# Expert slots of a one-core transformer block: from blocks of 128 to pairs of blocks of 64

**Profile.** One profiled execution on the slowest core, in us unless ns is written; L12 is line 12 of the kernel. 1 busy time (PEld: TensorE's weight loads), 2 busy tenths in 40 slices (PEclk: granted clock), 3 DMA queues, 4 the chain that ended last, 5 costly groups with the idle time before them and its releaser, 6 DMA issues.

```text
span 215.0 us, 4716 instructions
## 1 busy us (share of the span) xinstructions
PE 192.9 (90%) x1558; PEld 164.5 (77%) x1558; DVE 108.3 (50%) x433; ACT 81.3 (38%) x275; POOL 91.4 (42%) x113
## 2 busy tenths in 40 slices
PE   7998798799987988878759799999999999999993
PEld 5896585456765856657544489999999999999982
DVE  5006275845445486565757046777777823100143
ACT  2007435698575774675120332322222222322100
POOL 8973000375583765876374003222223322435200
PEclk9999699999999999999958999999999999999999
DMA  6980015599999930101124885678778777651232
GB/s 174 394 191 22 0 34 143 79 225 221 192 166 336 422 124 18 40 0 40 37 68 96 226 231 160 149 163 172 154 175 189 169 161 152 152 130 18 26 98 85
DMA packets 18441, 30.28 MB, mean 141 GB/s; under 512 B 1703, under 2 KB 14969, under 8 KB 17906
## 3 DMA queue, kind: packets, MB, share of 16 engines
q1 hardware_dynamic: 15650, 27.57, 48.9%
q0 software_dynamic: 2768, 2.41, 8.0%
HBM read 22.03 MB, written 7.93 MB: 139 GB/s over the span
## 4 chain that ended last, share of the span: by engine, by line
PE 68%; DVE 10%; issue 7%; ACT 6%; POOL 4%; DMA 2%; SPq 1%; DVEq 0%; ACTq 0%; POOLq 0%
PE ps L1302 15%; PE ps L1289 11%; PE ps L1290 11%; PE ps L1187 4%; PE ps L1042 3%; ACT Eb L655 3%; PE ps L1122 3%; PE ps L1170 3%; POOL Eb L544 2%; PE ps L1032 2%; DVE mx L807 2%; PE ps L1094 2%; PE ps L1141 2%; PE ps L1095 2%; PE ps L1278 2%
## 5 line engine op out<-in xcount | busy, mean ns | idle before, releaser
L597 POOL DMA_INDIRECT sums<-mid,slot_row x15 | 23.6, 1572 | 59.5 <-DVE mid L978 46.4
L1289 PE MATMUL ps<-XT,early 128*128 128x128 f32 x204 | 39.6, 276 | 0.6 <-ACT XT L733 0.6
L1290 PE MATMUL ps<-XT,early 128*128 128x128 f32 x204 | 39.4, 275 | 0.0
L739 ACT ACTIVATE mid<-ps 128x384 f32<-128x384 f32 x34 | 16.7, 491 | 57.7 <-PE ps L1290 57.7
L1302 PE MATMUL ps<-early,mid 128*128 x204 | 36.0, 326 | 0.0
L544 POOL TENSOR_TENSOR Eb<-Eb,rs 128x400 f32<-128x400 f32 (+2 forms) x23 | 20.2, 879 | 37.0 <-DVE rs L834 36.8
L1302 PEld LDWEIGHTS ps<-early,mid 128*128 128x128 f32 x204 | 32.8, 190 | 0.0
L1289 PEld LDWEIGHTS ps<-XT,early 128*128 128x128 f32 x204 | 31.0, 192 | 1.0 <-issue 1.0
L1290 PEld LDWEIGHTS ps<-XT,early 128*128 128x128 f32 x204 | 31.0, 192 | 0.0
L978 DVE TENSOR_SCALAR mid<-ps,mid 128x192 f32<-128x192 f32 x17 | 7.1, 418 | 31.6 <-PE ps L1302 28.7
L655 ACT ACTIVATE Eb<-ps,mx 128x100 f32<-128x100 f32 (+1 forms) x60 | 19.8, 344 | 5.9 <-DVE mx L807 3.0
(11 more groups left out here) (192 smaller groups left out, 349.0 us busy)
## 6 DMA issues: line engine op xcount, KB each, us to landing
early<-in_w SPq DMA_DIRECT2D x17, 576.0 KB
early<-in_w SPq DMA_DIRECT2D x4, 1152.0 KB, 17.0
slots_in<-zero SPq DMA_DIRECT2D x1, 3977.0 KB, 24.4
pT<-in_patches SPq DMA_DIRECT2D x6, 392.0 KB, 6.9
mid<-slots_in SPq DMA_DIRECT2D x17, 97.0 KB, 3.5
vrep<-values SPq DMA_DIRECT2D x2, 384.0 KB
wsb<-in_weights SPq DMA_DIRECT2D x1, 720.0 KB
wsb<-in_weights SPq DMA_DIRECT2D x1, 438.8 KB
```

What stands on the lines that cost most here:

```text
L597: pool.indirect_dma_start(out=sums, out_offset=bass.IndirectOffsetOnAxis(ap=slot_row[:, b:b + 1], axis=0), in_=ysb[:, b % 3, :], in_offset ...
L739: act.activation(hT[:, b % 2, 3 * n:3 * n + 3, :], ps[:, 2 * (b % 2) + n, 0:3 * P].rearrange("p (f m) -> p f m", f=3), ACT.Gelu_apprx_tanh ...
L1289: pe.matmul(o, W1[:, w, 0, P * f:P * f + P], XT[:, b % 2, 0, :], start=True, stop=False)
L1290: ins = pe.matmul(o, W1[:, w, 1, P * f:P * f + P], XT[:, b % 2, 1, :], start=False, stop=True)
```

**Starting point.**

| | before |
|---|---|
| median of the runs | 216.86 us |
| the profiled execution: time, span | 216.84 us, 215.0 us |
| PE busy over the span | 192.9 us (90%) |
| PE weight loads (PEld) busy | 164.5 us (77%) |
| DVE, ACT, POOL busy | 108.3, 81.3, 91.4 us |
| DMA share and rate in 150 to 170 us | 0.77, 164 GB/s |
| PE busy and granted clock in 150 to 170 us | 20.00 of 20 us, 1.00 |
| expert stage (first `hidden` to the end) | from 122.5 us |

**Computes.**

```python
B, N, D, E, F, K = (2, 512, 192, 8, 768, 2)
logits = x @ gate_w + gate_b
probs = jax.nn.softmax(logits, axis=-1)
topv, topi = jax.lax.top_k(probs, K)
topv = topv / jnp.sum(topv, axis=-1, keepdims=True)
comb = jnp.sum(topv[..., None] * jax.nn.one_hot(topi, E, dtype=x.dtype), axis=2)
h = jax.nn.gelu(jnp.einsum('bnd,edf->bnef', x, w1) + b1)
y = jnp.einsum('bnef,efd->bned', h, w2) + b2
ffn_out = jnp.einsum('bne,bned->bnd', comb, y)
...
return ffn_out + bk_scale * spec_out
```

**Patch.** Blocks are of 64 slots now, at most 26, and a step takes two of them (possibly of two experts), so there are 13 steps. In the first product, each block of 64 is multiplied by its own expert's W1, so there are 24 products with 64 moving columns a step. In the second, the two blocks use the two halves of the stationary columns and of the output partitions. Only one W2 is addressed by register; ScalarE copies the second block's W2 to a buffer. Each step loads two W1, each with its bias as a 97th row in one DMA. The indirect DMA adds the two halves of a step into two accumulators in DRAM, which are summed at the end. The transposes go to one PSUM bank and follow `hidden`, and the output is written from two queues.

```diff
-    NB = (2 * N - E) // P + E
+    NHB = (2 * N - E) // HP + E
+    NB = -(-NHB // 2)
...
             def load_w1(b):
 
                 w = b % NW
-                e = nc.sync.value_load(ebi[0:1, b:b + 1], min_val=0, max_val=E - 1)
+                es = [nc.sync.value_load(ebi[0:1, 2 * b + k:2 * b + k + 1], min_val=0, max_val=E - 1) for k in range(2)]
                 if b >= NW:
                     sp.wait_ge(s_h1, 2 * (b - NW + 1))
-                sp.dma_start(W1[0:H, w, :, :], w1[bass.DynSlice(e, 1)].rearrange("e p (a f) -> p (e a) f", a=2)).then_inc(s_w1[w], 16)
-                sp.dma_start(W1[H:H + 1, w, 1, :], b1[bass.DynSlice(e, 1)]).then_inc(s_w1[w], 16)
+                for k in range(2):
+                    sp.dma_start(W1[0:H + 1, w, k, :, :], w1[bass.DynSlice(es[k], 1)].rearrange("e p (a f) -> p (e a) f", a=2)).then_inc(s_w1[w], 16)
...
+                for k in range(2):
+                    sp.dma_start(xg[HP * k:HP * k + HP, b, :], xs_halves[bass.DynSlice(rows_[k], 1)].rearrange("b p n -> p (b n)")).then_inc(s_xg[b % 4], 16)
...
+            def copy_w2(b):
+
+                e = nc.scalar.value_load(ebi[0:1, 2 * b + 1:2 * b + 2], min_val=0, max_val=E - 1)
+                if b >= 2:
+                    act.wait_ge(s_y, 2 * (b - 1))
+                act.activation(W2B[:, b % 2, :, :], W2[:, bass.DynSlice(e, 1), :, :].rearrange("p e m n -> p (e m) n"), ACT.Copy).then_inc(s_w2b, 1)
...
             for b in range(NB):
...
+                gelu(b, 0)
+                if b + 1 < NB:
+                    copy_rows(b + 1)
+                gelu(b, 1)
+                copy_w2(b)
...
                 for f in range(FM):
-                    o = ps[:, 2 * (b % 2) + f // 3, P * (f % 3):P * (f % 3) + P]
-                    pe.matmul(o, W1[:, w, 0, P * f:P * f + P], XT[:, b % 2, 0, :], start=True, stop=False)
-                    ins = pe.matmul(o, W1[:, w, 1, P * f:P * f + P], XT[:, b % 2, 1, :], start=False, stop=True)
+                    for k in range(2):
+                        o = ps[:, 2 * (b % 2) + f // 3, P * (f % 3) + HP * k:P * (f % 3) + HP * k + HP]
+                        pe.matmul(o, W1[0:H, w, k, 0, P * f:P * f + P], XT[0:H, b % 2, 0, HP * k:HP * k + HP], start=True, stop=False)
+                        ins = pe.matmul(o, W1[0:H + 1, w, k, 1, P * f:P * f + P], XT[0:H + 1, b % 2, 1, HP * k:HP * k + HP], start=False, stop=True)
                     if f % 3 == 2:
                         ins.then_inc(s_h1, 1)
...
-                    ins = pe.matmul(o, hT[:, b % 2, f, :], W2[:, bass.DynSlice(e, 1), f, :].rearrange("p e n -> p (e n)"), start=(f == 0), stop=(f == FM - 1))
-                ins.then_inc(s_y, 1)
+                    one = pe.matmul(ps[0:HP, 4 + b % 2, 0:D], hT[:, b % 2, f, 0:HP], W2[:, bass.DynSlice(e, 1), f, :].rearrange("p e n -> p (e n)"),
+                                    start=(f == 0), stop=(f == FM - 1))
+                    two = pe.matmul(ps[HP:P, 4 + b % 2, 0:D], hT[:, b % 2, f, HP:P], W2B[:, b % 2, f, :], start=(f == 0), stop=(f == FM - 1))
+                one.then_inc(s_y, 1)
+                two.then_inc(s_y, 1)
...
             for b in range(NB):
+                hidden(b)
                 if b + 1 < NB:
                     spread(b + 1)
-                hidden(b)
                 if b == 0:
                     turn_shares()
...
+                if b == NB - 1:
+                    spectral(0, T - 1)
                 if b >= 1:
-                    outputs(b - 1)
-            spectral()
-            for k in range(len(LAST) - 1):
+                    outputs(b - 1, e)
+                e = output_expert(b)
+            spectral(T - 1, T)
+            outputs(NB - 1, e)
+            for k in range(len(LAST)):
                 picked(k)
-            outputs(NB - 1)
-            picked(len(LAST) - 1)
```

More of the change, by code:

```diff
@@ L14, with vit_block @@
 P = 128
[L17 to L22, removed]
+CONSTS = (("ident", 128), ("headmask", 6), ("vmask", 192), ("iota", 8), ("blocks_from", 10), ("through", 64),
+          ("block", 26), ("before", 128), ("alternate", 37),
+          ("token", 5), ("dummy", 1), ("column", 128), ("half_rows", 1))
+def vit_block(nc, patches, places, weights_in, biases_in, memory, w1, w2, b2, out_w, out_b, bk_scale, consts, out):
     B, S, D = out.shape
@@ L28, in vit_block @@
     M = memory.shape[0]
-    E, F = b1.shape
+    E, F = w1.shape[0], w1.shape[2] // 2
     H = D // 2
@@ L33, in vit_block @@
     ROWS = [min(P, N - P * t) for t in range(T)]
-    NB = (2 * N - E) // P + E
+    HP = P // 2
+    NHB = (2 * N - E) // HP + E
+    NB = -(-NHB // 2)
+    assert NHB % 2 == 0
     DS = D + 2
     NW = 3
-    HP = P // 2
     FM = F // P
@@ L65, in vit_block @@
         vmask = const("vmask")
-        early = sb("early", [P, NW * 2 * F + E * FM * D])
+        early = sb("early", [P, NW * 4 * F + E * FM * D])
         pT = sb("pT", [P, CK, N + D])
-        sel = sb("sel", [S + 1, N + D])
         h = sb("h", [P, T, D])
@@ L104, in vit_block @@
         mT = sb("mT", [P, 2, M])
-        mkd = sb("mkd", [P, 2, HH, M])
+        mkd = pT[:, :, :].rearrange("p c n -> p (c n)")[:, 2 * T * DS:2 * T * DS + 2 * HH * M].rearrange("p (a j n) -> p a j n", a=2, j=HH)
         mvz = sb("mvz", [P, NH, 32])
@@ L108, in vit_block, with after_attention @@
         Eb = sb("Eb", [P, NE_, 512])
+        later = [0]
+        def after_attention(parts, n):
+            c = later[0]
+            later[0] += n
+            assert later[0] <= NE_ * 512
+            return Eb[:, :, :].rearrange("p k n -> p (k n)")[0:parts, c:c + n]
         mx = sb("mx", [P, NE_, NH])
@@ L115, in vit_block @@
         a1T = sb("a1T", [P, 2, N])
-        th = sb("th", [H, 2, 2, P])
+        XT = sb("XT", [P, 2, 2, P])
+        th = XT[0:H]
         df = sb("df", [H, 2, 2, P])
         fT = sb("fT", [P, 2, N])
+        sel = fT[0:S + 1, :, :].rearrange("p a n -> p (a n)")[:, 0:N + D]
         m8 = sb("m8", [P, T, 8])
@@ L129, in vit_block @@
         assert T * P == 5 * P
-        cmp5 = sb("cmp5", [P, E, T])
+        cmp5 = after_attention(P, E * 2 * T).rearrange("p (a n) -> p a n", n=2 * T)
         nblk = sb("nblk", [P, E])
-        cmp8 = sb("cmp8", [P, E, E])
+        cmp8 = after_attention(P, E * E).rearrange("p (a n) -> p a n", n=E)
         base = sb("base", [P, E])
         cend = sb("cend", [P, E])
[L135 to L138, removed]
+        cmpb = after_attention(1, NHB * E).rearrange("p (a n) -> p a n", n=E)
+        ebf = sb("ebf", [1, NHB])
+        ebi = sb("ebi", [1, NHB], I32)
+        gapb = after_attention(1, NHB * E).rearrange("p (a n) -> p a n", n=E)
         gap = sb("gap", [1, E])
-        row_f = sb("row_f", [1, NB])
-        row_i = sb("row_i", [1, NB], I32)
+        row_f = sb("row_f", [1, NHB])
+        row_i = sb("row_i", [1, NHB], I32)
         sl3 = sb("sl3", [P, 2, E])
@@ L148, in vit_block @@
         asg = sb("asg", [2 * B, S])
-        dre = sb("dre", [2 * B, S, 2])
+        dre = after_attention(2 * B, S * 2).rearrange("p (a n) -> p a n", n=2)
         dsq = sb("dsq", [2 * B, 2])
@@ L153, in vit_block @@
         one32 = sb("one32", [2 * B, 1])
-        bw = sb("bw", [B, S, 2])
-        z = sb("z", [B, S, 2])
-        zz = sb("zz", [B, S, 2])
+        bw = after_attention(B, S * 2).rearrange("p (a n) -> p a n", n=2)
+        z = after_attention(B, S * 2).rearrange("p (a n) -> p a n", n=2)
+        zz = after_attention(B, S * 2).rearrange("p (a n) -> p a n", n=2)
         zn = sb("zn", [B, S])
         zr = sb("zr", [B, S])
-        ft = sb("ft", [B, 2, S])
+        ft = after_attention(B, 2 * S).rearrange("p (a n) -> p a n", n=S)
         R = E + 3
@@ L164, in vit_block @@
         bk = sb("bk", [R, D])
-        W1 = early[:, 0:NW * 2 * F].rearrange("p (w a f) -> p w a f", w=NW, a=2)
-        W2 = early[:, NW * 2 * F:].rearrange("p (e m n) -> p e m n", e=E, m=FM)
-        XT = sb("XT", [P, 2, 2, P])
+        W1 = early[:, 0:NW * 4 * F].rearrange("p (w k a f) -> p w k a f", w=NW, k=2, a=2)
+        W2 = early[:, NW * 4 * F:].rearrange("p (e m n) -> p e m n", e=E, m=FM)
+        W2B = vrep[:, :, :].rearrange("p b n -> p (b n)")[:, 0:2 * FM * D].rearrange("p (k m n) -> p k m n", k=2, m=FM)
         spare = mid[:, NB * DS:]
@@ L170, in vit_block @@
         ysb = spare[:, 2 * FM * P:2 * FM * P + 3 * D].rearrange("p (k n) -> p k n", k=3)
+        acc2 = spare[:, 2 * FM * P + (3 + T) * D:2 * FM * P + (3 + 2 * T) * D].rearrange("p (t n) -> p t n", t=T)
         acc = spare[:, 2 * FM * P + 3 * D:2 * FM * P + (3 + T) * D].rearrange("p (t n) -> p t n", t=T)
@@ L177, in vit_block @@
         vrev = pT[0:1, :, :].rearrange("p c n -> p (c n)")[:, used + N:used + 2 * N]
+        table = sb("table", [1, 1])
         slot_dummy = sb("slot_dummy", [P, NB])
@@ L184, in vit_block @@
         xs_rows = xs_dram.rearrange("b p n -> (b p) n")
-        sums = nc.dram_tensor("sums", [1 + N + P, D], F32).ap()
-        FIN_BANK = (2, 3, 6, 7, 4 + (NB - 2) % 2)
```

(150 more changed lines are left out.)

**Predicted.** TensorE was taken to bound the expert stage: 216.9 us before, plus 15.4 us for 13 steps of 7.53 us against seventeen blocks of 4.85 us, plus 2 us of later start, gave 234 us, range 226 to 243.

**After the run.** The changed kernel takes 740.66 us (median; 737.97 to 741.84), and the kernel before, in the same runs, 218.25 us: 3.42 times as long, with an interval of 3.41 to 3.44.

What follows compares the result with a forecast made beforehand.

Steps and rivals of the forecast that it cites:

- The added loads run beside TensorE: Expert stage: the added loads run beside TensorE; the DMA share, 0.77 at 164 GB/s, rises to perhaps 0.9.
- A product with 64 columns takes 0.223 us like one with 128: First products: the weight load, still 128 columns wide, sets the pace; 24 x 0.223 = 5.35 us a step.
- The granted clock stays at 1.00: Expert stage: TensorE's granted clock, 1.00 from 150 to 170 us before the change, was carried over without a term.
- A step is 7.53 us, and 13 of them 97.9 us; the stage starts 2 us later: Expert stage: 13 steps cost 15.4 us more than seventeen blocks; first tokens behind two W1 add about 2 us.
- The two blocks' second products run side by side in two column tiles: Second products: two column tiles run side by side, so a step's second products stay near 1.96 us.
- ScalarE's copy of W2 and the two accumulators stay off the path: Expert stage: the W2 copy on ScalarE and the two accumulators run beside TensorE, adding nothing to the sum.
- The way to the other side: First products at 0.12 us, loads setting 6.5 us a step: about 217 us, or 203; chance within 2% 0.08, faster 0.05.

**Why the prediction was wrong.**

The forecast was 234 us; 740.7 us were measured. The main cause is the shape of one DMA: W1 with its bias row in 97 rows. Each such load of 582 KB took 22.8 us, and 13 steps wait for two each. With nothing changed but 15 rows of zeros added to the load, 112 in all, the kernel took 268.0 us, so 472.7 us of the 740.7 hang on the row count. With 106 rows it took 476.2 us, and the kernel before with 97 rows alone, and none of the rest of the change, 541.5 us instead of 216.7. A row of W1 is one DMA packet. In mid-stage, one of these packets was under way at a time with 97 rows, two with 106, and mostly sixteen with 112; the rates of all DMA were 31 GB/s with 97 rows and 60 GB/s with 106.

The Trainium skill, "DMA: Bandwidth & Descriptors", section "Why a DMA increments its semaphore by 16 and not by 1", says that a DMA is spread over the largest number of engines up to 16 that divides, on both its sides, the size of the slowest dimension that is not of size 1. By that rule 97 rows go to 1 engine, 106 to 2, and 96 and 112 to 16. The runs agree: one and two packets of W1 at a time, DMA shares of 0.10 and 0.18, and times of 740.7 and 476.2 us for 97 and 106 rows; 269.2 and 268.0 us for 96 and 112.

Point by point:

- *The added loads run beside TensorE, since the DMA share rises only from 0.77 to perhaps 0.9.* This step failed. It took the rate of the loads before, and only their bytes from the change. The diff also changes the loads' shape, and a rate read from a profile holds for the shape that was measured. With 112 rows it held: PE was busy for 20.00 of 20 us in each stretch from 130 to 230 us.
- *A product with 64 columns takes 0.223 us like one with 128, because its weight load sets the pace.* Right at full clock (2.4 GHz, granted clock 1.00): 0.22 us with 64 columns and 0.22 us when the same columns were streamed twice. That it is the load of the stationary operand that takes the 0.22 us is argued from this, not measured by itself. The Trainium skill, "TensorE: Matmul & The Clock Gate", section "LDWEIGHTS (loading the stationary operand)", says that a load's time goes by its columns and not by its rows; by its formula, P / 1.2 in ns, 128 columns are about 107 ns, an estimate. The trace agrees at full clock, where an f32 product is two instructions and 0.22 us, with 96 and 97 rows as with 128 before, but not at half clock, where it was 0.43 us.
- *The granted clock stays at 1.00, as before the change.* Not said as a step of the sum, but in it, and wrong. With 64 columns and 112 rows, the mean clock of 20 us went between 0.50 and 0.91 from 130 to 230 us, with TensorE busy all the time. Twice the streaming with the same loads brought it to 1.00 and the time from 268.0 to 241.4 us. So some 26.6 us hang on the clock once the loads of W1 are quick; in the measured kernel, which waits 30 us a step, the clock is at half speed too, and the wait covers it.
- *A step is 7.53 us, and 13 of them 97.9 us; the stage starts 2 us later.* Nearly right, once the row count and the clock are out of the way. With 112 rows and each block's columns streamed twice, a step took 7.88 us, of which 2.10 us are second products (forecast 1.96) and 0.42 us the first of the first products. Its first products began at 127.5 us, and those of the kernel with 112 rows and 64 columns at 124.7 us, against 122.5 before; the first tokens took 5.7 and 5.9 us to land instead of 3.35. The 0.35 us more a step and the 3 us more of later start are the 7 us from the forecast of 234 us to this kernel's 241.4.
- *The two blocks' second products run side by side in two column tiles.* Right: 2.10 us for twelve products of 192 columns, where the six with full width took 1.95 us. The row that it was read from has stationary operands of 32 columns and not of 64, so it was an extrapolation.
- *ScalarE's copy of W2 and the two accumulators stay off the path.* Right: none of them releases a wait of TensorE from 120 to 240 us in the kernel with 112 rows and the columns streamed twice.
- *The way to the other side: a product takes 0.12 us, the loads set 6.5 us a step, and the time is about 217 us.* It did not come: the product took 0.22 us. Its sum is off as well: 13 x 6.5 us are 84.5 us, 2 us more than the 82.5 before, which gives about 219 us, or 221 with the later start.

So three things stand behind the 740.7 us against 218, taken away in this order: 473 us for the 97 rows, 27 us for the clock, and about 24 us that stay at full clock. Of these, 20 us are the steps, since 13 of 7.88 us are 102.4 us where 17 blocks of 4.85 us were 82.5: the first products need 13 x 24 = 312 loads of the stationary operand instead of 17 x 12 = 204. The other 5 us are the later start of the stage. The last two things are hidden in the measured kernel by the first, and show only once it is taken away.

**What to carry to other kernels.**

Before a load is given one more row, look at the divisors of its row count: here a bias row saved a small DMA and made each load of W1 take 22.8 us, where one of 112 rows landed 6.4 us after its issue. Fill the count up, or keep the odd row apart: 112 rows and 96 + 1 rows took the same time. And a product whose moving side is narrower than its stationary operand saves nothing in f32 here, and can lose the clock besides: halving the block saved 24% of the first product's columns (26 x 64 for 17 x 128), but took its loads of the stationary operand from 204 to 312, one for each product, and by the 0.22 us a product these set the time.

**What the runs showed of the hardware that was not expected.**

- With loads of 97 rows of 6 KB, one came every 22.8 us, a row of 234 ns after the other; one of 112 rows landed 6.4 us after its issue, among the same other loads. SyncE stood up to 20 us in the issue of a load.
- So slow a queue does not look full: with 97 rows the DMA share was 0.10 and the rate 31 GB/s while TensorE waited 30.63 us a step for it.
- TensorE can be busy without a break by the profile and still be granted half the clock: 20.00 of 20 us busy at 0.50 with 64 moving columns a product. The same 20 us with the columns streamed twice were at 0.94, and those after at 1.00.
- Twice the streaming, with the same loads of the stationary operand, made a kernel 26.6 us faster.
